# Causal mask added by VectorE in PSUM, and context matmuls of two heads in alternation

## The diff under test

In the second attention alone, TensorE issues no mask matmuls; the score matmuls start their PSUM regions themselves, and VectorE adds the mask to the four diagonal blocks of a unit in PSUM, in one instruction whose end it waits for ahead of the maxima. In both attentions the context matmuls go by key block first and head second, where they went by head first.

```diff
@@ masks (TensorE)
+                if layer == FFN1:
+                    return
                 for h in range(2):
                     diagonal = S[u % 2][:, h, :].rearrange("p (a s) -> p a s", a=2)[:, :, 0:P]
                     pe.matmul(diagonal, W["identb"][:, :], W["maskneg"][:, :].unsqueeze(1).broadcast_to((P, 2, P)),
@@ scores (TensorE)
                         last = pe.matmul(S[u % 2][:, h, at:at + P], qk[r, 0, q_at:q_at + P], qk[r, 1, k_at:k_at + P],
-                                         start=False, stop=at == 2 * P)
+                                         start=layer == FFN1, stop=layer == FFN1 or at == 2 * P)
@@ context (TensorE)
-                for h in range(2):
-                    dst = ctx_ps[HD * h:HD * (h + 1), :]
-                    f = slice((2 * hp + h) * HD, (2 * hp + h + 1) * HD)
-                    w = PT[:, n % 2, h, :]
-
-                    pe.matmul(dst[:, 0:SEQ], V[:, 2 * g, f], w[:, 0:SEQ], start=True, stop=False)
-                    last = pe.matmul(dst[:, P:SEQ], V[:, 2 * g + 1, f], w[:, SEQ:SC], start=False, stop=True)
+                for k, (a, at, to) in enumerate(((0, 0, SEQ), (P, SEQ, SC))):
+                    for h in range(2):
+                        f = slice((2 * hp + h) * HD, (2 * hp + h + 1) * HD)
+                        last = pe.matmul(ctx_ps[HD * h:HD * (h + 1), a:SEQ], V[:, 2 * g + k, f], PT[:, n % 2, h, at:to],
+                                         start=k == 0, stop=k == 1)
@@ new function (VectorE)
+            def masked(u):
+
+                diagonals = S[u % 2].rearrange("p h (a s) -> p h a s", a=2)[:, :, :, 0:P]
+                mask = W["maskneg"][:, :].unsqueeze(1).unsqueeze(1).broadcast_to((P, 2, 2, P))
+                dve.tensor_tensor(diagonals, diagonals, mask, ALU.add).then_inc(s_masked.sem, 1)
+                dve.wait_ge(s_masked.sem, s_masked.at(FFN1, u + 1))
@@ attention (VectorE)
                         dve.wait_ge(s_acc.sem, s_acc.at(layer, u + 1))
+                        if layer == FFN1:
+                            masked(u)
                         dve.tensor_reduce(negm[:, u % 2, 0, :], S[u % 2][:, :, 0:P], AX_X, ALU.max, negate=True)
```

More of the change, by code:

```diff
@@ L379, in build @@
         s_acc = signal("s_acc", UNITS, RUNITS)
+        s_masked = Signal(sem("s_masked"), [0, 0, UNITS])
         mx, p_exp, p_inv, p_norm = signal("mx", UNITS), signal("p_exp", UNITS), signal("p_inv", UNITS), signal("p_norm", UNITS)
```

## What the kernel has to compute

```python
scores = jnp.einsum('bhqd,bhkd->bhqk', q, k) * scale
causal = jnp.tril(jnp.ones((s, s), dtype=bool))
scores = jnp.where(causal, scores, -jnp.inf)
attn = jax.nn.softmax(scores, axis=-1)
ctx = jnp.einsum('bhqk,bhkd->bhqd', attn, v)
...
x = x + 0.5 * _L0_ffn_ref(_layernorm(x, axis=-1), ...)    # first attention
x = x + _L0_attn_ref(_layernorm(x, axis=-1), ...)         # retention
x = x + 0.5 * _L0_ffn_ref(_layernorm(x, axis=-1), ...)    # second attention
```

## The kernel as it stood

| what | value |
|---|---|
| time, median of 3 runs | 356.36 us (356.35 to 356.5) |
| profiled execution, its own time | 356.91 us |
| its span on the slowest core | 355.1 us |
| TensorE matmul busy | 324.1 us (91%) |
| VectorE busy | 284.3 us (80%) |
| ScalarE busy | 258.1 us (73%) |
| GpSimd busy | 184.9 us (52%) |

### One profiled run, no edit

The page is one execution under the profiler, slowest core; times in us unless marked ns, Lnnn a source line. Parts: engine busy times, 40 slices in busy tenths (PEclk is TensorE's granted clock), DMA queues, the critical chain, the costliest instruction groups (busy, mean ns, idle before and its releaser), DMA issues.

```text
span 355.1 us, 7766 instructions; the slowest of 8 cores (351.9 to 355.1 us)
## 1 busy us (share of the span) xinstructions
PE 324.1 (91%) x2656; PEld 282.0 (79%) x2656; DVE 284.3 (80%) x801; ACT 258.1 (73%) x726; POOL 184.9 (52%) x276
## 2 busy tenths in 40 slices
PE   7858889899999899989998889899999999999996
PEld 7646667588788898978888788677778778999995
DVE  3998999958487999898699658878783638799895
ACT  2866998778958787754665757687775786789893
POOL 2346899998373433031248752487798636211100
PEclk9989999999999999999999999899999999999999
DMA  6950220012760000000000000121210000000000
GB/s 136 232 159 8 83 60 31 0 32 71 188 211 0 3 3 0 2 2 0 2 0 2 1 2 30 62 90 62 76 75 31 32 0 2 0 3 3 15 3 16
DMA packets 11320, 15.32 MB, mean 43 GB/s; under 512 B 1936, under 2 KB 6928, under 8 KB 11152
## 3 DMA queue, kind: packets, MB, share of 16 engines
q1 hardware_dynamic: 11280, 14.82, 14.4%
HBM read 10.62 MB, written 0.26 MB: 31 GB/s over the span
## 4 chain that ended last, share of the span: by engine, by line
PE 46%; DVE 23%; POOL 14%; ACT 6%; issue 4%; DMA 4%; SPq 1%; DVEq 0%; POOLq 0%; ACTq 0%
POOL G L628 8%; PE scores L973 7%; PE bank L973 5%; PE bank L1189 4%; PE bank L1004 4%; PE transposes L1189 4%; PE transposes L973 4%; PE scores L1180 4%; DVE gated L1661 4%; POOL E L585 3%; DMA E<-E 3%; DVE V L1657 3%; PE transposes L1048 3%; PE scores L1034 3%; PE bank L1061 2%
## 5 line engine op out<-in xcount | busy, mean ns | idle before, releaser
L766 ACT ACTIVATE G<-scores,negm 128x128 f32<-128x128 f32 (+1 forms) x128 | 52.1, 422 | 16.8 <-DVE negm L1544 16.5
L628 POOL TENSOR_SCALAR G<-G,rinv 128x128 f32<-128x128 f32 (+1 forms) x128 | 61.4, 498 | 4.6 <-DVE rinv L1538 4.6
L1661 DVE TENSOR_TENSOR gated<-V,gated 128x256 fp32r<-128x256 f32 x128 | 61.1, 482 | 0.0
L645 POOL TENSOR_SCALAR gated<-V 128x256 fp32r<-128x256 f32 x30 | 14.9, 499 | 74.4 <-DVE V L1657 70.9
L1657 DVE TENSOR_TENSOR V<-V,scores 128x256 f32<-128x256 f32 x124 | 50.8, 411 | 3.1 <-PE scores L1180 1.2
L856 ACT ACTIVATE gated<-V 128x256 fp32r<-128x256 f32 x98 | 40.4, 413 | 15.4 <-DVE V L1657 14.9
L841 ACT ACTIVATE V<-scores,c_cols 128x256 f32<-128x256 f32 x86 | 39.8, 469 | 7.6 <-PE scores L973 6.0
L1180 PE MATMUL scores<-gates,sel 128*128 128x256 f32 x124 | 37.8, 309 | 6.5 <-DVE V L1657 6.3
L585 POOL TENSOR_TENSOR E<-E 128x512 f32<-128x512 f32 x19 | 25.5, 1341 | 24.4 <-DVE E L1531 14.3
L1034 PE MATMUL scores<-E 64*128 64x128 f32 x384 | 30.4, 292 | 2.7 <-POOL E L585 2.5
L1189 PE MATMUL transposes<-gated,hi_rew 128*128 128x256 f32 x124 | 32.7, 286 | 0.0
(11 more groups left out here) (321 smaller groups left out, 1025.0 us busy)
## 6 DMA issues: line engine op xcount, KB each, us to landing
E<-E SPq DMA_DIRECT2D x30, 128.0 KB, 2.1
C<-in_rew SPq DMA_DIRECT2D x8, 256.0 KB, 5.3
E<-in_rew SPq DMA_DIRECT2D x4, 256.0 KB, 3.1
c_decay<-in_decay SPq DMA_DIRECT2D x1, 1024.0 KB, 10.0
G<-in_wv SPq DMA_DIRECT2D x2, 256.0 KB, 6.5
c_ow<-in_ow SPq DMA_DIRECT2D x1, 512.0 KB, 7.9
N<-in_rew SPq DMA_DIRECT2D x2, 256.0 KB, 2.7
E<-in_rwv SPq DMA_DIRECT2D x2, 256.0 KB, 4.9
```

The lines of the kernel that those rows point to most:

```text
L628: last = pool.tensor_scalar(w, w, rinv[:, n % NPB, q, h:h + 1], 1.0, ALU.mult, ALU.mult)
L766: last = act.activation(prob[:, u % NPB, h, a:b], S[u % 2][:, h, a:b], ACT.Exp, bias=negm[:, u % 2, q, h:h + 1], accum_out=rsum[:, u % NPB ...
L1661: dve.tensor_tensor(gated_lo(e), hsb[e % NH], gated_hi(e).bitcast(F32), ALU.subtract)\
```

## A guess before measuring

The prediction took a three-unit ring of waits through TensorE, VectorE, the swapping DMA and GpSimd to bound the second attention's steady part. It summed +2.1 - 0.9 + 0.3 = +1.5 us to 357.9 us, range 356.2 to 359.7 us.

## Timing with the edit

The edit cost 0.94% of the run time.

The changed kernel takes 359.96 us (median of 4 runs, 359.57 to 360.52), the kernel before 356.43 us. The ratio is 1.0094, interval 1.0073 to 1.0115: slower by 0.94%, which is 3.4 us (the medians differ by 3.5 us). Forecast were 357.9 us and 356.2 to 359.7 us: the direction holds, the size is more than twice the forecast 1.5 us, and the median lies outside the range.

The account below looks back on a forecast made before the run.

Parts of the forecast that it names:

- The price of the addition (0.7 us) and of the mask matmuls (0.23 us a unit): Second attention: VectorE's addition over 512 elements per partition takes 0.7 us; TensorE loses two mask matmuls a unit, 0.23 us.
- The steady part: Second attention after its start: three additions on the chain cost +2.1 us, mask matmuls dropped four times there give -0.9 us.
- a ring of three units over the swapping DMA: Steady second attention: scores, maxima, rotation three units later, swapping DMA, GpSimd, back to TensorE; 3.64 us a unit.
- The 10.92 us for three units: Steady second attention: one turn of the waiting chain, read as 250.51 - 239.59 us between VectorE's maxima.
- The alternation of the two heads in the context: Context matmuls: almost nothing gained, counted 0, since the second head's first product already runs beside the first head's second.
- The forecast's rival: Contexts of both attentions: alternation saves 0.15 us a unit, -2.7 us, turning the sum to -1.2 us, 355.2 us; faster 0.17.
- some 18 contexts on the chain: Both attentions: the number of contexts on the chain of waits, each 0.15 us shorter, for -2.7 us.
- VectorE gets fuller: Start of the second attention: VectorE gains 0.7 us in units of 3.64, so rotations may come late, +0.3 us.

## Review

### Why the prediction was wrong

The main cause of the loss is the mask addition as serial work on VectorE between scores and maxima. (A unit is the attention of two heads; the times of units below run from the start of one unit's scores to that of another's, in the median of eight cores. A ring is a chain of waits that comes back to where it began, one or more units later.) Shown: with the mask moved alone, the kernel is slower by 0.78% (0.63 to 0.93), with the alternation alone by 0.02% (-0.10 to 0.13), and with no mask on either engine it is faster by 0.29%.

- **The price of the addition (0.7 us) and of the mask matmuls (0.23 us a unit): right.** The addition takes 684 ns. Without mask matmuls TensorE needs 3.24 us a unit instead of 3.46 us.
- **The steady part, forecast at +2.1 - 0.9 us: right in size by luck, wrong in the way.** Units 4 to 13 grew from 34.6 to 35.8 us, by 1.2 us, and without any mask they take 33.7 us: 2.1 us for VectorE's mask, 0.9 us back from TensorE. The forecast put the addition on a ring of three units over the swapping DMA, passed three times. On the chain of the changed kernel's slowest core the addition stands six times from 241 to 278 us, and four units in a row close a ring within one unit: mask, maxima, exponentials, reciprocal, next mask, 3.61 us; the chains of the other seven cores show it too. Without the 0.6 us of the addition that ring is about 3.0 us, an estimate, and TensorE's 3.46 us set the pace; what TensorE was relieved of beyond that ring was worth nothing. That ring isn't all: with the reciprocal behind the maxima it leaves the chain, and only 0.3 us of the 1.2 us come back. The 10.92 us for three units, from which the forecast read its ring, were those of the slowest core; the median of eight cores was 10.5 us, TensorE's pace.
- **The alternation of the two heads in the context, forecast at 0: right.** The context takes 0.80 us in the new order and 0.81 us in the old. The four weight loads for both heads, of 134 ns each, were done within 0.20 us already before the change. The forecast's rival, by which a context 0.15 us shorter would make the kernel faster, did not come; its count of some 18 contexts on the chain was wrong as well, for the chain before has 14. The Trainium skill, page "TensorEngine Tiling (Array Packing)", section "Tiling Modes", says that different tiles can execute weight loads and matmuls in parallel; the trace agrees, since these loads are for two column halves.
- **The step that failed most is the start, "VectorE gets fuller", forecast at +0.3 us.** Units 0 to 4 grew by 1.7 us in the median core, from 15.7 to 17.4 us. VectorE was busy for 11.1 of 12 us there already on a core whose clock held, and its list is in order: the new addition of unit 0 came ahead of the low part that TensorE's value projection waits for, and TensorE's idle time at that place went from 0.2 to 1.07 us. On the chain the delay then runs through TensorE's projections, VectorE's rotations and the swapping DMA to the scores of unit 4. With the mask of the first four units back on TensorE, the loss fell from 0.94% to 0.29%; in the span of the median core half of it came back, by a quarter of the units.
- **Not in the forecast at all: the granted clock at the start.** From 222 to 234 us it was under 1.00 on 2 of 8 cores before and on 6 after, on two of them 0.72. Before, units 0 to 4 took 1.2 us longer on a core where it fell. Without a mask on either engine units 0 to 4 took 17.0 us too, with the clock under 1.00 on seven cores. So the lost clock alone lengthens the start by some 1.3 us and VectorE's addition alone by 1.1 us (16.9 us with the mask on both engines, on the seven cores whose clock held, against 15.8 us before on six such cores), but the whole change by no more than 1.7 us: where VectorE holds TensorE up anyway, the clock adds little. In the changed kernel they took 17.1 and 17.4 us on the two cores whose clock held, 17.2 to 17.9 us on the four with 0.86, and 18.2 us on the two with 0.72. With the mask on both engines the kernel was still slower by 0.64% (0.38 to 0.90). So most of the loss stands without the clock; how much of the rest is the clock's is open. The slowest core, which sets the time, lay 1.6 us above the median core before and 2.0 us after, a difference within the scatter of the runs.

### What to carry to other kernels

Before work is moved from the fullest engine to one that looks freer, read the list of the receiving engine where it is fullest, not its average share: VectorE was at 80% over the span but at 92% where the attention starts, and there the larger part of the loss arose. Then follow every ring that passes through the receiving engine, also those that close within one unit and were not on the chain before: here the old limit was TensorE's 3.46 us a unit, and the move itself lengthened another ring to 3.61 us. Read the pace of a loop from several cores, not from the slowest alone.

### What the runs showed of the hardware

The granted clock of TensorE at the start of the second attention went with 0.2 us of mask matmuls a unit. From 222 to 234 us, in one profiled execution of each kernel, it was under 1.00 on 28 of 32 cores in the four kernels without them in the first units, and on 8 of 32 in the four with them; the records there are at half level (1.2 GHz) for part of the stretch. It doesn't need VectorE's addition: without any mask it fell on seven of eight cores. Ahead of it TensorE waits more than once, in the changed kernel 1.59 us for the normalised input (1.38 us before) and 0.91 us for the low part. Which of these pauses decides was not tried.

What a fall of the clock costs depended on who set the pace. In the three kernels without VectorE's addition in the second attention, units 0 to 4 took 15.6 to 16.4 us on the eleven cores whose clock held and 16.9 to 17.2 us on the thirteen where it was 0.86. In the changed kernel, where VectorE holds TensorE up, the same fall shows as 17.2 to 17.9 us against 17.1 and 17.4 us.
